# A front without a block for the weights: first row tiles normed while the weights land, weights split on three engines, front steps with PSUM banks of their own

### What does this kernel compute?

```python
# x: (4, 512, 512), y (context): (4, 512, 256), H = 16 heads of HD = 32
y_dca, y_main = y[:, -16:, :], y[:, :-16, :]
kv_dca = (y_dca @ Wkv_dca + bkv_dca).reshape(b, 16, 2, H, HD)
k_dca, v_dca = _ln(kv_dca[:, :, 0], kn_dca_w, kn_dca_b), kv_dca[:, :, 1]
q = _ln((layernorm(x) @ Wq + bq).reshape(b, 512, H, HD), qn_w, qn_b)
k, v = _ln(y_main @ Wk + bk, kn_w, kn_b), y_main @ Wv + bv      # per head
ctx = attn(q, k, v) + attn(q, k_dca, v_dca)                     # softmax each
x1 = x + ctx @ Wo + bo
h2 = layernorm(x1)
out = x1 + experts(h2, top 6 of 64) + shared_swiglu(h2)
```

### What does the change do?

The first block is gone. The front steps s = 1 to 6 (units -6 to -1) have their own code on each engine, and units 0 to 15 follow as before.

- The loads come in the order of their first use: rows of tile 0, Wq, its context, Wk with two biases and the norm's columns, tile 1, then Wv, Wkv_dca and the rest. Wo, bo and the gate's weights are loaded in step 1.
- GpSimd makes the identity first, and signals it, then the other constants.
- Tile 0 is normed and turned while Wq lands. VectorE takes the means out of Wq and Wk, ScalarE rounds them, VectorE subtracts. Wv's remainder, the biases' means and Wkv_dca's work are GpSimd's, in steps 1 to 3. Wo is split on GpSimd in units 0 to 3.
- In the front VectorE empties the q and k products and adds the bias at once; before, ScalarE copied and GpSimd added. The squares, ScalarE's before, and the remainder of k, VectorE's before, are GpSimd's there.
- Each kind of product and transpose in the front has its own banks: rows turned in 0, v in 1, q in 2 and 3, k in 4 and 5, k turned in 6, q turned in 7. The product of the 16 extra context rows is made in step 4.

The core of the diff (the removed block is in the kernel above):

```diff
+        wq_in_place, wk_in_place, wv_in_place = (prob_row[:, a * D:z * D] for a, z in ((0, DC), (DC, DC + YC), (DC + YC, DC + 2 * YC)))
+        wd_in_place, wo_in_place = flat(ao_even[:]), flat(ao_odd[:])
+        wd_hi, wd_lo = (wo[:, i].rearrange("p c n -> p (c n)").rearrange("p (c n) -> p c n", c=YC) for i in range(2))
         ND = NB * DCA
...
+        CENTRED = dict(wq0=1, wq1=2, wk=3, bias=4, wd=5, bd=6)
+        ROUNDED = dict(wq0=1, wq1=2, wk=3, wv=4, wd_v=5, wd_k=6, picked=7)
+        SPLIT = dict(wq0=1, wq1=2, cols=3, wk=4, cd=5, kvd0=6, kvd1=7)
+        POOL_SPLIT = dict(wv=1, bias=2, wd_v=3, wd_k_centred=4, bd=5, wd_k=6, wo=6 + DC)
...
+        FX, FV, FK_T, FQ_T = 0, 1, 6, 7
+        front_q = lambda j: 2 + j % 2
+        front_k = lambda j: 4 + j % 2
...
-        UNITS = range(-7, TILES)
+        FRONT, UNITS = range(-7, 0), range(TILES)
...
+            def front_begin():
+                sp.dma_start(xa[:, 0, :], xrows[0:P, :]).then_inc(xa_in[0].sem, 16)
+                weights(wq_in_place, "Wq", DC, wq_in)
+                sp.dma_start(ca[:, 0], ins["ctxT"][0].rearrange("(c p) n -> p c n", p=P)[:, :, 0:P]).then_inc(ca_in[0].sem, 16)
+                weights(wk_in_place, "Wk", YC, wk_in)
+                row_to_all(bq, "bq", wk_in)
+                row_to_all(bk, "bk", wk_in)
+                sp.dma_start(lnw[:], ins["ln_cols"]).then_inc(wk_in, 16)
+                load_x(1)
+                weights(wv_in_place, "Wv", YC, wv_in)
+                weights(wd_in_place, "Wkv_dca", YC, wv_in)
+                row_to_all(bv[:], "bv", wv_in)
+                row_to_all(bd, "bkv_dca", wv_in)
+                sp.dma_start(cd[:], ins["ctx_dcaT"].rearrange("(c p) n -> p c n", p=P)).then_inc(wv_in, 16)
+                sp.wait_ge(consts_done, 2)
+                sp.dma_start(table.rearrange("(p n) c -> p (n c)", p=P), empty_rows).then_inc(scratch_and_wo, 16)
+
+            def front(s):
+                store(s - 3, 0, q_hi, q_lo, q_low, q_out)
+                if s == 4:
+                    sp.wait_ge(split, SPLIT["kvd1"])
+                    sp.dma_start(kvd, kvd_rows[0:ND, :]).then_inc(scratch_and_wo, 16)
+                if s == 6:
+                    load_ring(0)
+                    load_ring(1)
+                    load_ring(2)
+                load_x(s + 1)
+                if s == 1:
+                    weights(wo_in_place, "Wo", DC, scratch_and_wo)
+                    row_to_all(bo[:], "bo", scratch_and_wo)
+                    sp.dma_start(wg[:], ins["gate_wT"].rearrange("(c p) n -> p c n", p=P)).then_inc(scratch_and_wo, 16)
+                if s == 4:
+                    sp.wait_ge(scratch_and_wo, SCRATCH_AND_WO)
+                    dca_keys(T - 1)
+                    dca_values(0)
+                store(s - 2, 2, k_hi, k_lo, k_low, k_out)
+
+            front_begin()
+            for u in FRONT[1:]:
...
+            def constants():
+                pool.memset(ident[:], 0.0)
+                pool.memset(eps5[:], 1e-5)
+                pool.memset(eps6[:], 1e-6)
+                pool.memset(std[:], 1.0)
+                pool.drain()
+                pool.affine_select(out=ident[:], in_=ident[:], compare_op=ALU.not_equal, fill=1.0, base=0,
+                                   pattern=[[-1, P]], channel_multiplier=1)
+                pool.drain().then_inc(consts_done, 1)
...
+                pool.memset(empty[:, :, 0:1], NO_ROW)
+                pool.drain().then_inc(consts_done, 1)
...
+            def without_means(ap, means, groups):
+                pool.tensor_tensor(ap, ap, bc(means.unsqueeze(2), [P, groups, HD]), ALU.subtract)
+                pool.drain().then_inc(pool_split, 1)
+
+            def rest(out, full, high):
+                pool.tensor_tensor(out, full, high.bitcast(F32), ALU.subtract).then_inc(pool_split, 1)
+
+            halves = lambda ap, i: ap.rearrange("p (c k n) -> p c k n", c=YC, k=2)[:, :, i, :]
...
+            def front_weights(s):
+                if s == 1:
+                    pool.wait_ge(rounded, ROUNDED["wv"])
+                    rest(flat(wv_lo[:]), wv_in_place, flat(wv_hi[:]))
+                    pool.wait_ge(centred, CENTRED["bias"])
+                    without_means(bqk[:].rearrange("p a (g d) -> p (a g) d", d=HD), sums_b[:], 2 * H)
+                    pool.wait_ge(rounded, ROUNDED["wd_v"])
+                    rest(wd_lo[:, :, D:2 * D], halves(wd_in_place, 1), wd_hi[:, :, D:2 * D])
+                if s == 2:
+                    pool.wait_ge(centred, CENTRED["wd"])
+                    without_means(halves(wd_in_place, 0).rearrange("p c (g d) -> p c g d", d=HD),
+                                  sums_d[:], YC * H)
+                    pool.wait_ge(centred, CENTRED["bd"])
+                    pool.tensor_tensor(bd[:, D:2 * D], bd[:, D:2 * D], bv[:], ALU.add)
+                    without_means(bd[:, 0:D].rearrange("p (g d) -> p g d", d=HD), sums_bd[:], H)
+                if s == 3:
+                    pool.wait_ge(rounded, ROUNDED["wd_k"])
+                    rest(wd_lo[:, :, 0:D], halves(wd_in_place, 0), wd_hi[:, :, 0:D])
+
...
+            def squares(j, v, sq, given, summed, done, dca):
+                if not tile(j):
+                    return
+                pool.wait_ge(given.sem, given.value(j, 1))
+                if dca and j % T == T - 1:
+                    pool.wait_ge(kd_in.sem, kd_in.value(j // T, 16))
+                if j >= 1:
+                    pool.wait_ge(summed.sem, summed.value(j - 1, 1))
+                pool.tensor_tensor(sq[:], v[:, j % 2, :], v[:, j % 2, :], ALU.mult).then_inc(done.sem, 1)
+
+            def k_rest(j):
+                if not tile(j):
+                    return
+                pool.wait_ge(k_high.sem, k_high.value(j, 1))
+                pool.tensor_tensor(k_lo[:], k_full[:], k_hi[:].bitcast(F32), ALU.subtract).then_inc(k_low.sem, 1)
+
+            def front(s):
+                squares(s - 2, kb, sq_k, k_bias, k_sum, k_sq, True)
+                scaled(s - 2, kb, H, k_sum, kn_ready)
+                scaled(s - 2, qb, 0, q_sum, qn_ready)
+                front_weights(s)
+                squares(s - 1, qb, sq_q, q_bias, q_sum, q_sq, False)
+                k_rest(s - 2)
+
+            def wo_part(c):
+                if c == 0:
+                    pool.wait_ge(scratch_and_wo, SCRATCH_AND_WO)
+                    pool.wait_ge(kvd_ready, 1)
+                if c >= DC:
+                    return
+                src = wo_in_place[:, c * D:(c + 1) * D]
+                pool.tensor_copy(wo_hi[:, c, :], src)
+                pool.drain()
+                pool.tensor_tensor(wo_lo[:, c, :], src, wo_hi[:, c, :].bitcast(F32), ALU.subtract).then_inc(pool_split, 1)
+
...
+            def means(ap, out):
+                dve.tensor_reduce(out, ap, AX, ALU.add)
+                dve.drain()
+                dve.tensor_scalar(out, out, 1.0 / HD, None, ALU.mult)
+
+            def without_means(ap, given, groups):
+                dve.tensor_tensor(ap, ap, bc(given.unsqueeze(2), [P, groups, HD]), ALU.subtract)
+                dve.drain().then_inc(centred, 1)
...
+            def front_begin():
+                row_stats(0)
+                dve.wait_ge(consts_done, 1)
+                scales(-7)
+                dve.wait_ge(wq_in, 16)
+                means(grouped(wq_in_place), sums_q[:])
+                xt_rest(0, FX)
+                ctx_rest(0)
+                dve.drain()
+                for i in range(2):
+                    raw, hi, lo, given = wq_half(i)
+                    without_means(grouped(raw), given, DC // 2 * H)
+                row_stats(1)
+                for i in range(2):
+                    raw, hi, lo, given = wq_half(i)
+                    dve.wait_ge(rounded, i + 1)
+                    weight_rest(lo, raw, hi)
+                dve.wait_ge(wk_in, 64)
+                means(grouped(wk_in_place), sums_k[:])
+                dve.tensor_scalar(lnw[:, 0:2], lnw[:, 0:2], SC, None, ALU.mult).then_inc(split, 1)
+                dve.drain()
+                without_means(grouped(wk_in_place), sums_k[:], YC * H)
+                means(bqk[:].rearrange("p a (g d) -> p (a g) d", d=HD), sums_b[:])
+                dve.drain().then_inc(centred, 1)
+                scales(-6)
+                dve.wait_ge(rounded, ROUNDED["wk"])
+                weight_rest(flat(wk_lo[:]), wk_in_place, flat(wk_hi[:]))
+
+            def front_dca(s):
+                if s == 1:
+                    dve.wait_ge(wv_in, WV_IN)
+                    means(wd_in_place.rearrange("p (c k g d) -> p c k g d", c=YC, k=2, d=HD)[:, :, 0],
+                          sums_d[:].rearrange("p (c g) -> p c g", c=YC))
+                    dve.drain().then_inc(centred, 1)
+                    means(grouped(bd[:, 0:D]), sums_bd[:])
+                    dve.drain().then_inc(centred, 1)
+                if s == 2:
+                    dve.tensor_copy(cd_hi, cd[:])
+                    dve.drain()
```

(193 more changed lines are left out.)

250 lines of the change are left out of this document (95 added, 155 removed).

### Where does the old version spend its time?

One profiled execution on the slowest core, in us unless ns is written; L12 is line 12 of the kernel. 1 busy time (PEld: TensorE's weight loads), 2 busy tenths in 40 slices (PEclk: granted clock), 3 DMA queues, 4 the chain that ended last, 5 costly groups with the idle time before them and its releaser, 6 DMA issues. The chain is left out here.

```text
span 1855.9 us, 36481 instructions
## 1 busy us (share of the span) xinstructions
PE 1737.8 (94%) x12110; PEld 1587.5 (86%) x12110; DVE 1098.8 (59%) x2175; ACT 1036.2 (56%) x1897; POOL 720.2 (39%) x692
## 2 busy tenths in 40 slices
PE   0579999999999999999989999999999999999997
PEld 0458888888888888999989999999999999999986
DVE  6345565776767653343456666666666666666645
ACT  0457766666555544122356666666666666666644
POOL 2231222233332320034124655555554555555533
PEclk9789999999999979999999999999999999999988
DMA  3244343333322512421267778677777777777765
GB/s 133 72 131 113 104 111 95 106 110 87 111 86 81 174 46 86 151 70 47 82 190 214 218 212 232 198 239 208 234 207 221 215 212 224 215 231 207 233 177 166
DMA packets 149083, 289.89 MB, mean 156 GB/s; under 512 B 29198, under 2 KB 66318, under 8 KB 139648
## 3 DMA queue, kind: packets, MB, share of 16 engines
q1 hardware_dynamic: 116112, 238.21, 39.3%
q0 software_dynamic: 32880, 50.51, 13.0%
HBM read 243.73 MB, written 64.52 MB: 166 GB/s over the span
## 5 line engine op out<-in xcount | busy, mean ns | idle before, releaser
L1842 POOL DMA_INDIRECT out<-y,ids_s x128 | 206.2, 1611 | 295.3 <-ACT y L1973 253.0
L2092 PE MATMUL ps<-xt_hi,gu_hi 128*128 128x256 f32 (+1 forms) x1920 | 315.5, 286 | 0.0
L2092 PE MATMUL ps<-xt_lo,gu_hi 128*128 128x256 f32 (+1 forms) x1920 | 301.1, 279 | 0.0
L2092 PE MATMUL ps<-xt_hi,gu_lo 128*128 128x256 f32 (+1 forms) x1920 | 300.4, 278 | 0.0
L1877 DVE TENSOR_TENSOR gu_lo<-raw_gu,gu_hi 128x1408 fp32r<-128x1408 f32 x132 | 214.5, 1625 | 114.7 <-ACT gu_hi L1874 114.6
L2092 PEld LDWEIGHTS ps<-xt_hi,gu_hi 128*128 128x128 f32 (+1 forms) x1920 | 261.3, 181 | 6.9
L958 ACT ACTIVATE prob<-ps 128x512 f32<-128x512 f32 x256 | 152.1, 597 | 185.9 <-PE ps L1229 183.9
L2092 PEld LDWEIGHTS ps<-xt_lo,gu_hi 128*128 128x128 f32 (+1 forms) x1920 | 253.4, 180 | 0.0
L2092 PEld LDWEIGHTS ps<-xt_hi,gu_lo 128*128 128x128 f32 (+1 forms) x1920 | 253.1, 180 | 0.0
L1822 POOL DMA_INDIRECT xg<-h_rows,ids_g x128 | 193.0, 1508 | 119.3 <-POOL ids_g L1817 50.6
L1930 ACT ACTIVATE h_hi<-h 128x256 fp32r<-128x256 f32 (+1 forms) x240 | 100.4, 418 | 225.1 <-DVE h L1999 225.1
(11 more groups left out here) (299 smaller groups left out, 3027.2 us busy)
## 6 DMA issues: line engine op xcount, KB each, us to landing
raw_gu<-in_w_gu SPq DMA_DIRECT2D x71, 1408.0 KB, 8.1
raw_d<-in_w_d SPq DMA_DIRECT2D x71, 512.0 KB, 3.9
raw_d<-in_w_d SPq DMA_DIRECT2D x71, 192.0 KB, 4.4
qs<-qk_rows SPq DMA_DIRECT2D x192, 64.0 KB, 2.0
ks<-qk_rows SPq DMA_DIRECT2D x192, 64.0 KB, 2.0
xa<-in_x SPq DMA_DIRECT2D x16, 256.0 KB, 2.8
qk_rows<-k_hi SPq DMA_DIRECT2D x16, 256.0 KB, 2.2
qk_rows<-k_lo SPq DMA_DIRECT2D x16, 256.0 KB, 2.5
```

Of the source, the lines that this page charges most:

```text
L1842: pool.indirect_dma_start(out=out, out_offset=bass.IndirectOffsetOnAxis(B.ids_s[:, p, k:k + 1], 0), in_=B.y[:, p, k, :], in_offset=None, b ...
L2092: last = pe.matmul(gu_banks(c, m)[half], w[:, p, half, d, o:o + m], x[:, x_p, d, 0:W], start=i == 0, stop=i == len(steps) - 1)
```

### How fast was the old version?

| what | before |
|---|---|
| median of three runs | 1860.74 us (1855.91 to 1868.09) |
| profiled execution, its own time | 1857.75 us |
| its span | 1855.9 us |
| busy: PE, PEld | 1737.8 us (94%), 1587.5 us (86%) |
| busy: DVE, ACT, POOL | 1098.8 (59%), 1036.2 (56%), 720.2 us (39%) |
| chain that ended last | PE 46% of the span, every other engine 1% or less |

### What was expected?

Behind the front TensorE was taken to bound the kernel. First scores near 18 + 60 = 78 us instead of 132.7 gain about 55 us, 12 of it from the steps: 1806 us, range 1794 to 1822 us.

### Did it help?

New time over old: 0.9706, so faster.

The changed kernel takes 1807.82 us as the median of four runs (1798.46 to 1811.12), against 1860.06 us (1855.91 to 1868.09) of the kernel before beside it: a ratio of 0.9706, with a 95% interval from 0.9657 to 0.9755, or some 52 us less. The profiled execution took 1807.95 us, its span is 1806.2 us.

The account below looks back on a forecast made before the run.

Parts of the forecast that it names:

- an earlier start: Ahead of the first query product: it needs only first rows and Wq, starting near 18 us, not 61.46; some 43 us.
- shorter steps: First query product to first scores: own banks give 10 us a step, not 13.5, plus 10 us for weights; gains 12.
- one for one to the end: Behind the front: TensorE is busy 99.5% from 200 to 300 us, so the front's whole gain moves the end.
- a round sum for these passes: Weight work in the first three front steps: some 10 us more in all.
- The other side that was named: Front: GpSimd's weight passes and chain stretch six steps to 19 us each; time stays 1860 us; within 1%: 0.04.

Follow-up runs that it names:

- the padded kernel: The kernel before with 16 one-column fills more on GpSimd in the first block, nothing else changed: 1851.61 us against 1864.79, ratio 0.9930.

### Why the prediction held, and which of its terms did not

The forecast was 1806 us, from a gain of 55 us: 43 by an earlier start, 12 by shorter steps, and one for one to the end. Measured were 1807.8 us. The larger term is right. That the sum came within 2 us is luck: the steps' term came out near nothing, and a gain of some 10 us that the forecast did not know of filled the place.

**The main cause is the start, and it was sized rightly.** The first query product of the front starts at 17.26 us instead of 61.46, 44.2 us earlier, against 43 forecast. With the first block put back (it splits all weights, Wo too, and makes the product of the 16 extra rows) and the new steps kept, it stands at 61.68 us again, and the kernel takes 1833.2 us. So the missing block is worth 25 us of the time, for part of its work now lies in the steps.

The forecast had Wq's passes begin at 9.65 us and counted three of 2.29 us, for means, subtraction and remainder, and a microsecond or two for the row tile. They begin at 7.22 us, since the kernel no longer waits for Wo there, and with the tiles' own work between them take 10.0 us: two misses of some 2 us that cancel.

Holding the first product until Wq, Wk, Wv and Wkv_dca are all split, on the same three engines, moves it to 37.95 us: so 20.7 us of the 44.2 come from splitting on demand. Of the other 23.5 us, 18.0 lie behind the last split of the kernel before, which ended at 43.4 us: the product of the 16 extra rows, its store, the barrier, and the load and norm of tile 0 stood there. That three engines have all split at 37.95 instead of 43.4 us is the rest, though Wo, which took 3.6 us of VectorE's time in the block, is no longer among these weights; by these figures, dividing the split among three engines won little in itself.

**The step that failed is the gain of the steps.** The forecast put the way from the first query product to head 0's first scores at 60 us, against 71.2 before: five steps of 10 us, and 10 us for weight work in them. It was 66.7 us. The steps with their weight work came near the forecast, at 58.4 us. What the sum put at nothing is the leg from tile 5's query product, which ends the five steps, to the first scores: it takes 8.4 us, in which TensorE waits 4.0 us for q and k to come back from DRAM. In the kernel before it took 3.6 us.

Inside the 58.4 us the two parts were mis-sized against each other. With the block back, and so no weight work in the steps, they take 9.0 us each; the weight work and the product of the 16 rows cost 13.3 us more, and not 10. The banks matter: with two shared banks, and the order that they need, the first scores come 19.1 us later. But the work that leaves the start comes back in the steps. Tile 1's remainder, which its query product needs, is VectorE's; its rows were rounded at 26.5 us, but it started at 33.66 us, because the sum of tile 0's squares stands ahead of it in VectorE's program, and that waits for GpSimd's passes on Wv, the biases and Wkv_dca. These are slow there: a remainder of 128x1024 takes 2.38 us on GpSimd and 1.23 us on VectorE. The Trainium skill, GPSIMD Engine Reference, section "Elementwise — side-by-side cycle accounting", gives 1.96 as the ratio for a two-input pass; the trace has 1.93, and agrees. The forecast had a round sum for these passes; that VectorE's order makes the next tile wait for them was not in it. Leaving out the five passes on Wkv_dca and its bias, 9 us in sum, brought the scores forward by 3.0 us only, since the passes kept stand in the same queue.

**The rest of the steps' gain was given back behind the first scores.** From there to the query product of tile 7, a mark in steady attention, the changed kernel takes 54.5 us and the kernel before 49.3. The difference lies ahead of tile 6's query product. There TensorE is busy for 21.3 of 23.6 us at a mean granted clock of 0.64, and in the kernel before for 15.2 of 18.4 us at 1.00, with nearly the same products: it is not idle for longer, its products take longer. From 92 to 104 us the clock is at 0.50. An idle gap of 4 us before the scores, while q and k come back from DRAM, was not what cost this: with TensorE kept at work there the clock fell some 8 us later, and tile 7's product came at 139.9 instead of 138.5 us, 53.9 us behind the first scores. What lets it fall is not settled.

So in steady attention the lead is 43.6 us. From the first query product to tile 7's the changed kernel takes 121.2 us, the kernel before 120.5, and the kernel with the block put back 104.7: the new steps win 15.9 us by themselves, and 16.5 us are lost again where the weights are split in them.

**One for one to the end holds for the front, and some 10 us came on top.** The stretch of the expert items takes 1053.6 us where the kernel before has 1063.8. There GpSimd's first scatter of expert rows started 6 us after its rows were ready, the next gather came late, and TensorE waited 6.4 us for its rows. A second trace of the kernel before has the same wait of 6.7 us. Sixteen small fills added to GpSimd's program ahead of the first step, and nothing else, take the wait away, bring the stretch to 1053.6 us and the kernel from 1864.8 to 1851.6 us. So this part of the measured gain isn't owed to the front's design, but to how many instructions stand ahead in GpSimd's program. Forecast from the front alone, with the 43.6 us measured here, the time would have been near 1817 us, still in the range given, 1794 to 1822 us.

The other side that was named, GpSimd's passes stretching six steps to 19 us each, showed in the first step, 17.1 us, and in no other.

### What carries over to other kernels?

Work that is moved off a serial start goes into some engine's queue: look at which in-order engine stands between the moved pass and the next product, and what of the critical chain is programmed behind it. When a sum is made of steps, count the leg behind the last step too. Read a front at marks (first product, first scores, a product in steady state) and not by the total, because behind it nearly the same instructions took up to 19 us more or less from trace to trace. And where a stretch that the diff doesn't touch gets faster, take a second trace of the kernel before, and shift its code alone, before the gain is credited to the change.

### What did the runs show of the hardware that was not expected?

What stands ahead in an engine's program can cost 10 us much later. In both traces of the kernel before, GpSimd stands at its first scatter of expert rows for 6 us with the rows ready and no other wait shown by the profile, and goes on some 2 us behind a packet of an instruction queue. From the view of the DMA queues of the kernel before, 947 to 948 us (packets, MB, share of 16 engines):

```profile
q14 instruction: 1, 0.01, 1.9%
```

The scatter starts at 949.83 us. In the padded kernel no such packet falls between 943 and 951 us, and the scatter starts at 949.92 us, 1.0 us behind its rows. That the fills take the wait away is measured; that GpSimd waits for that very packet is inferred from the times. The Trainium skill, Runtime: NRT & Kernel Launch, section "Instruction fetch mechanics", says that each engine's code is streamed in blocks by a DMA queue, that this is mostly hidden, and that a taken branch out of the loaded window waits for the fetch; the packets of the instruction queue in the middle of the span agree that code is loaded while the kernel runs. If that inference holds, this is a case that wasn't hidden.

The granted clock at the start of attention stayed at 1.00 in the kernel before, with TensorE busy 2.1 and 2.7 us of 4 in two windows from 136 us on. It fell to 0.50 in the changed kernel and its five variants there; in the run with the 4 us gap filled, the fall came behind two windows with 2.0 and 2.2 us of 4. The runs don't tell the two cases apart.
